# Graph attention layers of a decoder kernel: which operand of the aggregation is stationary, where the softmax weights are scaled, and which way round the result lies

### What is the reference?

```python
def gat_layer(x, adj, W, a_self, a_neigh, b):          # one graph; H, F_OUT = 8, 32; N = 256
    feat = jnp.einsum('nf,hfo->hno', x, W)
    attn_self = jnp.einsum('hno,ho->hn', feat, a_self)
    attn_neigh = jnp.einsum('hno,ho->hn', feat, a_neigh)
    e = attn_self[:, :, None] + attn_neigh[:, None, :]
    e = jax.nn.leaky_relu(e, LRELU_ALPHA)
    e = e + MASK_VAL * (1.0 - adj)[None, :, :]
    alpha = jax.nn.softmax(e, axis=-1)
    out = jnp.einsum('hnm,hmo->hno', alpha, feat) + b[:, None, :]
    out = jnp.transpose(out, (1, 0, 2)).reshape(out.shape[1], -1)
    return jax.nn.elu(out)

def per_graph(x, a):
    h = gat_layer(x, a, W0, a_self0, a_neigh0, b0)
    return gat_layer(h, a, W1, a_self1, a_neigh1, b1)

x = _layernorm(x + attention(x))                       # 4 batches of 256 rows, 256 wide
x = _layernorm(x + jax.vmap(per_graph)(ctx_512, x))    # the rows of x serve as the adjacency
x = _layernorm(x + mixture_of_experts(x))              # 8 experts, 2 of them for each row
```

### What was edited?

In `agg` the operands change places: 32 columns of the features are stationary in one of four column groups of the array, the transposed weights move (128 columns), and one call of `agg` now does four heads by 128 rows, from two units. The order of units changes with it: the first four units are heads 0 to 3 of both row halves. The result lies transposed in PSUM, so the sums of the exponentials can no longer be divided out there: VectorE takes the reciprocals of a unit's two sums right after `gexp`, and GpSimd multiplies the unit's exponentials by them (`scale_p`, two instructions of 128x256 float32) before `turn_p`. The bias and elu are done on transposed tiles, one half of the features at a time, with the bias as a scalar per partition. Layer 0's output is then already as layer 1 reads it, and `turn_h1` with its copy is gone; layer 1's output is turned back by four transposes (`turn_z`), and the sum with the rows of x reads it from PSUM.

```diff
+            def scale_p(n):                                            # GpSimd
+                pool.wait_ge(recip_ready, n + 1)
+                for i in range(2):
+                    ins = nc.gpsimd.tensor_scalar(Pm[:, n % 2, i, :], Pm[:, n % 2, i, :], grv[:, n % 2, i:i + 1], None, ALU.mult)
+                ins.then_inc(p_scaled, 1)
...
             def gexp(gl, q):                                           # ScalarE
                 if n >= 2:
+                    act.wait_ge(recip_ready, n - 1)
...
             def pt_copy(gl, q):
-                if n >= 2:
-                    act.wait_ge(agg_done, n - 1)
+                if n >= 4:
+                    act.wait_ge(agg_done, n // 2 - 1)
...
                 steps(b, 0)
-                misc_copy(h1T[:, :, :], misc, "h1", b)
...
             def graph_out(b):                                          # VectorE
-                dve.wait_ge(h_ready, 4 * b + 4)
-                link(nc.vector.tensor_tensor(res[:, 1], z[:, :, :], x1[:, b % 2], ALU.add))
+                dve.wait_ge(z_turned, b + 1)
+                nc.vector.tensor_tensor(res[:, 1], ps[:, MB, :].rearrange("p (a d) -> p a d", a=2), x1[:, b % 2], ALU.add
+                                        ).then_inc(z_read, 1)
...
-            def elu_in(b, L, it):
-                gl = 2 * b + L
-                dve.wait_ge(agg_done, 8 * gl + 4 * it + 4)
-                link(nc.vector.reciprocal(grv[:, :], psums[:, it, :]))
-                nc.vector.tensor_tensor(z[:, it, :].rearrange("p (h o) -> p h o", h=GH),
-                                        ps[:, MB, 0:D].rearrange("p (h o) -> p h o", h=GH),
-                                        bc(grv[:, :], 2, GO), ALU.mult).then_inc(misc_free, 1)
-                dve.wait_ge(misc_free, use("agg", b, L, it) + 1)
-                link(nc.vector.tensor_tensor(z[:, it, :], z[:, it, :], bvec[:, L, :], ALU.add))
-                nc.vector.tensor_scalar(zm[:, :], z[:, it, :], 0.0, None, ALU.min).then_inc(zneg, 1)
+            def reciprocal(gl, q):
+                n = gl * 8 + q
+                dve.wait_ge(p_ready, n + 1)
+                wait(dve, p_scaled, n - 1)
+                nc.vector.reciprocal(grv[:, q % 2, :], psums[:, q % 2, :]).then_inc(recip_ready, 1)
+
+            def elu_in(gl, g):
+                dve.wait_ge(agg_done, 4 * gl + 2 * g + 2)
+                wait(dve, h_ready, 2 * gl + g)
+                nc.vector.tensor_scalar(zb[:, :], ps[:, MB, S * g:S * g + S], bT[:, gl % 2, g:g + 1], None, ALU.add
+                                        ).then_inc(z_drained, 1)
+                dve.wait_ge(z_drained, 2 * gl + g + 1)
+                nc.vector.tensor_scalar(zm[:, :], zb[:, :], 0.0, None, ALU.min).then_inc(zneg, 1)
...
                     if q < 8:
                         mask_max(gl, q)
+                    if q >= 1:
+                        reciprocal(gl, q - 1)
...
             def features(b, L):                                        # TensorE
-                wait(pe, misc_free, use("feat", b, L))
+                wait(pe, z_drained, 4 * b + 2 * L)
...
                 def turn_p(q):
-                    pe.wait_ge(p_ready, gl * 8 + q + 1)
+                    pe.wait_ge(p_scaled, gl * 8 + q + 1)
...
-                def agg(q):
-                    it, hp = q // 4, q % 4
-                    pe.wait_ge(pt_free, gl * PTU + 2 + q + 1)
-                    for i in range(2):
-                        h = 2 * hp + i
-                        for jt in range(2):
-                            ins = nc.tensor.matmul(ps[:, MB, GO * h:GO * h + GO], PTg[:, q % 2, i, jt, :],
-                                                   feat[:, jt, GO * h:GO * h + GO], start=(jt == 0), stop=(jt == 1))
+                def agg(r):
+                    g, it = r // 2, r % 2
+                    pe.wait_ge(pt_free, gl * PTU + 2 + 2 * r + 2)
...
+                    for jt in range(2):
+                        for i in range(4):
+                            h = 4 * g + i
+                            ins = nc.tensor.matmul(ps[GO * i:GO * i + GO, MB, S * g + P * it:S * g + P * it + P],
+                                                   feat[:, jt, GO * h:GO * h + GO], PTg[:, r % 2, i // 2, i % 2, jt, :],
+                                                   start=(jt == 0), stop=(jt == 1), skip_group_check=True)
...
-                    if q >= 3:
-                        agg(q - 3)
+                    if q >= 4 and q % 2 == 0:
+                        agg(q // 2 - 2)
...
-            def turn_h1(b):
-                turn(ps[:, MB, :], z).then_inc(misc_full, 1)
+            def turn_z(b):
+                pe.wait_ge(h_ready, 4 * b + 4)
+                if b + 1 < B:
+                    pe.wait_ge(feat_in, 2 * b + 3)
+                for it in range(2):
+                    for g in range(2):
+                        ins = nc.tensor.transpose(ps[:, MB, D * it + P * g:D * it + P * g + P], zT[:, g, P * it:P * it + P],
+                                                  ident[:, :])
+                ins.then_inc(z_turned, 1)
...
                     self_neigh(b + 1, 0)
                     features(b + 1, 0)
                     turn_sn(2 * b + 2)
+                turn_z(b)
```

More of the change, by code:

```diff
@@ L50, in bc @@
     return a.to_broadcast(shape)
[L53 to L61, removed]
 def decoder_layer(nc, t, out):
@@ L129, in decoder_layer @@
         mT = carve([64, 2, S], BF16)
+        attnT = carve([P, 2, S])
+        wo = carve([P, 2, D])
         carve = carver(work[:, :])
@@ L132, in decoder_layer @@
         Pm = carve([P, 2, 2, S])
-        PTg = carve([P, 2, 2, 2, P])
+        PTg = carve([P, 2, 2, 2, 2, P])
         Mt = carve([P, 2, S])
         feat = carve([P, 2, D])
-        z = carve([P, 2, D])
-        zm = carve([P, D])
-        ze = carve([P, D])
+        zT = carve([P, 2, S])
+        zm = carve([P, S])
+        ze = carve([P, S])
+        zb = carve([P, S])
         h1T = carve([P, 2, S])
@@ L141, in decoder_layer @@
         orv = carve([P, S])
-        attnT = carve([P, 2, S])
-        wo = carve([P, 2, D])
         x2T = carve([P, 2, S])
@@ L179, in decoder_layer @@
         w0 = sb("w0", [FIN, D])
-        bvec = sb("bvec", [P, 2, D])
+        bT = sb("bT", [P, 2, 2])
         wa0 = sb("wa0", [FIN, 16])
@@ L200, in decoder_layer @@
         nmx = sb("nmx", [P, 2, 2])
-        psums = sb("psums", [P, 2, GH])
-        grv = sb("grv", [P, GH])
+        psums = sb("psums", [P, 2, 2])
+        grv = sb("grv", [P, 2, 2])
         gw = sb("gw", [P, 2, E])
@@ L265, in decoder_layer @@
         mt_full, mt_free = sem("mt_full"), sem("mt_free")
-        misc_full, misc_free = sem("misc_full"), sem("misc_free")
+        feat_full, feat_in = sem("feat_full"), sem("feat_in")
+        z_turned, z_read = sem("z_turned"), sem("z_read")
         t_full, t_free = sem("t_full"), sem("t_free")
@@ L276, in decoder_layer @@
         masked = sem("masked")
-        p_ready = sem("p_ready")
+        p_ready, recip_ready, p_scaled = sem("p_ready"), sem("recip_ready"), sem("p_scaled")
         agg_done = sem("agg_done")
-        zneg, zexp = sem("zneg"), sem("zexp")
+        zneg, zexp, z_drained = sem("zneg"), sem("zexp"), sem("z_drained")
         h_ready = sem("h_ready")
@@ L303, in decoder_layer @@
         out_ready = sem("out_ready")
[L305 to L313, removed]
         def norm_x1(b):
@@ L324, in wait, with unit @@
                 eng.wait_ge(sm, value)
+        def unit(q):
+            return q // 4, (q // 2) % 2, 2 * (q // 4) + q % 2
         def tiles_of(eng, step):
@@ L357, in _ @@
             sp.dma_start(w1g[:, :, :], t["w1g"].rearrange("(k p) n -> p k n", p=P)).then_inc(ld_gat, 16)
-            sp.dma_start(bvec[:, 0, :], t["avec"][4, :].partition_broadcast(P)).then_inc(ld_gat, 16)
-            sp.dma_start(bvec[:, 1, :], t["avec"][5, :].partition_broadcast(P)).then_inc(ld_gat, 16)
+            sp.dma_start(bT[:, :, :], t["bT"]).then_inc(ld_gat, 16)
             sp.dma_start(gw[:, :, :], t["gw"].rearrange("(k p) n -> p k n", p=P)).then_inc(rt_in, 16)
@@ L549, in _ @@
                     windows(b + 2)
+                for q in range(8):
+                    scale_p(16 * b + q)
                 if b >= 1:
                     scatter(b - 1)
+                for q in range(8):
+                    scale_p(16 * b + 8 + q)
                 if b + 1 < B:
@@ L639, in copy_maxima @@
                 nc.scalar.activation(mT[:, b % 2, :], ps[0:64, OB, 0:S // 2].bitcast(BF16), ACT.Copy).then_inc(mt_free, 1)
-            def misc_copy(dst, src, *name):
-                act.wait_ge(misc_full, turned(*name) + 1)
-                nc.scalar.activation(dst, src, ACT.Copy).then_inc(misc_free, 1)
             misc = ps[:, MB, :].rearrange("p (a d) -> p a d", a=2)
@@ L664, in gexp @@
                                                bias=nmx[:, q % 2, i:i + 1],
-                                               accum_out=psums[:, it, 2 * hp + i:2 * hp + i + 1])
```

(94 more changed lines are left out.)

### Where does the old version spend its time?

One profiled execution on the slowest core, in us unless ns is written; L12 is line 12 of the kernel. 1 busy time (PEld: TensorE's weight loads), 2 busy tenths in 40 slices (PEclk: granted clock), 3 DMA queues, 4 the chain that ended last, 5 costly groups with the idle time before them and its releaser, 6 DMA issues.

```text
span 735.1 us, 13856 instructions
## 1 busy us (share of the span) xinstructions
PE 554.0 (75%) x4417; PEld 398.2 (54%) x4418; DVE 424.7 (58%) x1144; ACT 329.7 (45%) x788; POOL 73.7 (10%) x131
## 2 busy tenths in 40 slices
PE   6466856789968589966789878675169999999950
PEld 4232435665746555745655747564157767776740
DVE  5868179725398725499634589365634444444427
ACT  1303425437535337546248467283234545454520
POOL 6000010000010100010200000200201111121112
PEclk9877998769887669989569855565569999999995
DMA  8424113100100040000010082000511101011014
GB/s 233 96 62 128 50 55 115 58 3 2 52 6 0 15 160 2 1 0 1 31 59 1 1 278 66 30 0 4 182 46 39 43 29 43 29 42 30 29 38 156
DMA packets 31516, 40.72 MB, mean 55 GB/s; under 512 B 4308, under 2 KB 26916, under 8 KB 31076
## 3 DMA queue, kind: packets, MB, share of 16 engines
q1 hardware_dynamic: 28216, 33.84, 15.3%
q0 software_dynamic: 1872, 5.13, 2.0%
q10 hardware_dynamic: 1380, 1.12, 0.5%
HBM read 30.75 MB, written 9.20 MB: 54 GB/s over the span
## 4 chain that ended last, share of the span: by engine, by line
PE 51%; DVE 24%; issue 9%; ACT 8%; DMA 4%; SPq 1%; POOL 1%; ACTq 1%; POOLq 0%; DVEq 0%
PE ps L1510 13%; PE ps L1523 6%; PE ps L1387 6%; PE ps L1294 5%; DVE w L858 5%; DVE work L948 3%; DVE work L943 3%; PE ps L1525 3%; PE ps L1375 3%; ACT work L663 2%; PE ps L1339 2%; PE ps L1312 2%; PE ps L1272 1%; DMA KS<-k_parts 1%; ACT w L685 1%
## 5 line engine op out<-in xcount | busy, mean ns | idle before, releaser
L1510 PE MATMUL ps<-work,w 128*128 128x128 f16 x1104 | 97.1, 228 | 0.3 <-issue 0.3
L1387 PE MATMUL ps<-work 128*128 128x32 f32 x512 | 87.6, 325 | 11.5 <-DVE work L958 8.2
L1387 PEld LDWEIGHTS ps<-work 128*128 128x128 f32 x512 | 86.6, 255 | 17.8 <-issue 12.5
L1510 PEld LDWEIGHTS ps<-work,w 128*128 x1104 | 78.7, 99 | 17.8 <-issue 1.3
L776 ACT ACTIVATE work<-ps,b1T 128x128 f32<-128x128 f32 x184 | 52.4, 367 | 77.7 <-PE ps L1510 77.7
L663 ACT ACTIVATE work<-work,nmx 128x256 f32<-128x256 f32 x128 | 63.6, 500 | 32.2 <-DVE nmx L952 32.2
L1134 DVE TENSOR_TENSOR work<-work 128x512 f16<-128x512 f32 x46 | 31.7, 691 | 72.5 <-ACT work L781 72.5
L858 DVE TENSOR_REDUCE w<-ps 128x2 f32<-128x512 f32 (+1 forms) x96 | 63.1, 685 | 13.7 <-PE ps L1229 7.3
L634 ACT ACTIVATE w<-ps 128x512 f32<-128x512 f32 x96 | 54.5, 599 | 31.8 <-PE ps L1274 21.2
L943 DVE TENSOR_TENSOR work<-ps,work 128x512 f32<-128x512 f32 x64 | 43.9, 686 | 39.3 <-ACT work L652 39.0
L1523 PE MATMUL ps<-w,work 128*128 x184 | 61.2, 380 | 1.6 <-issue 0.6
(11 more groups left out here) (195 smaller groups left out, 900.8 us busy)
## 6 DMA issues: line engine op xcount, KB each, us to landing
w<-in_w SPq DMA_DIRECT2D x14, 1024.0 KB, 7.6
work<-x_rows SPq DMA_DIRECT2D x23, 129.0 KB, 2.1
work<-in_w SPq DMA_DIRECT2D x2, 1024.0 KB, 7.3
w<-y_rows SPq DMA_DIRECT2D x8, 256.0 KB, 4.5
q_parts<-w SPq DMA_DIRECT2D x8, 192.0 KB, 2.8
w<-q_parts SPq DMA_DIRECT2D x8, 192.0 KB
w<-in_x SPq DMA_DIRECT2D x4, 256.0 KB, 6.0
w<-q_parts SPq DMA_DIRECT2D x8, 128.0 KB
```

The lines of the kernel that those rows point to most:

```text
L1387: ins = nc.tensor.matmul(ps[:, MB, GO * h:GO * h + GO], PTg[:, q % 2, i, jt, :], feat[:, jt, GO * h:GO * h + GO], start=(jt == 0), stop=(j ...
L1510: ins = nc.tensor.matmul(ps[:, 2 + 2 * par + half, P * f:P * f + P], w[:, k, ws, c0:c0 + P], xp[:, par, k, xs, :], start=(k == 0 and xs == ...
```

### How fast was the old version?

| | |
|---|---|
| median of 3 runs | 738.51 us (736.88 to 739.39) |
| the profiled execution, its own time | 736.92 us |
| its span | 735.1 us |
| mean granted TensorE clock | 0.806 of full speed |
| TensorE matmul busy | 554.0 us (75%) |
| VectorE busy | 424.7 us (58%) |
| ScalarE busy | 329.7 us (45%) |
| GpSimd busy | 73.7 us (10%), 131 instructions |

### Faster or slower?

The kernel needs nearly the same time, 0.39% more.

| | before | after |
|---|---|---|
| median, 13 runs each | 737.78 us (734.59 to 739.85) | 740.34 us (738.42 to 742.48) |
| the profiled execution, its own time (span) | 736.92 us (735.1) | 740.34 us (738.5) |
| mean granted TensorE clock | 0.806 | 0.804 |
| busy: TensorE matmul, VectorE, ScalarE, GpSimd | 554.0, 424.7, 329.7, 73.7 us | 508.3, 424.8, 328.2, 191.2 us |

The ratio is 1.0039, 95% interval 1.0023 to 1.0056: the kernel is slower by 0.4%, although TensorE is busy 46 us less.

A forecast was written before the change was run, and what follows sets the result against it. TensorE was taken to bound the second graph layers, VectorE the first. Second layers -15, tails -7, between layers -10, passes +2, back-transposes +4 and VectorE's reciprocals zero summed to -26 us: 712 us, range 697 to 734.

The forecast's parts named there:

- The aggregation costs 25 us instead of 87.6, and the second layers, which TensorE bounds, give 5 us each: Aggregation priced like the product with the values: 62 us less in eight layers; 5 us reach the end per overlapped second layer.
- -15 for these layers: Three second layers that overlap attention: 5 us each reaches the end, since ScalarE and the exponentials' loop come next.
- -7 for the tails: Last units of the other layers, where aggregations stand one behind another: about -7 us.
- -8 for shorter last aggregations: At each layer's end, a shorter last aggregation takes 1 us off the 1.3 us of exposed passes; +2 in all.
- -10 between layers: Between layers, multiplication, four transposes and copy leave the chain: 2.5 us with their hand-offs, four times, -10 us.
- +4 for the back-transposes: Back-transposes ahead of the next batch cost about 1 us, four times: +4 us.
- The passes hide behind the double buffer: GpSimd's two passes per unit, 0.4 us each, hide inside layers; about 1.3 us is exposed at each layer's end.
- The way to end slower: Second layers: TensorE's clock falls, stretching each by about 12 us, and GpSimd's passes run longer: near 752 us; slower 0.11.

### Why was the prediction wrong?

The forecast was 712 us, 26 us faster; the kernel came out 0.4% slower, 740.34 us. The main cause is the scaling of the exponentials, the reciprocal on VectorE and two GpSimd passes per unit, put between the exponentials and their transposes: it costs 4.7% of the time, about 34.5 us, and eats the 31.6 us that the rest of the change gives. With the scaling left out the kernel took 705.51 us (0.9571 of the kernel before); the scaling alone, added to the kernel before, made it 771.3 us (1.046). Each part has nearly the same price with and without the other: the scaling costs 4.7% under the new aggregation and 4.6% under the old.

- *The aggregation costs 25 us instead of 87.6, and the second layers, which TensorE bounds, give 5 us each.* Right in size: 28.1 us busy, and without the scaling those layers were 3.8, 4.7 and 5.7 us shorter than before the change (46.4, 45.5, 46.5 to 42.6, 40.8, 40.8). But TensorE does not bound the whole of such a layer: in batch 1 the fourth unit's transposes started 23.5 us after the layer's start before the change, after it and without the scaling, and the gain came behind them, 2.1 us by the last unit's transposes and the rest after. Without any scaling the forecast's terms, -15 for these layers, -7 for the tails and -8 for shorter last aggregations, -10 between layers, +4 for the back-transposes, make -36 us; -31.6 was measured, and no run takes the smaller terms apart. Between the layers part was lost where I saw a saving of 2.5 us: in batch 1 the stretch from elu to the next layer's matmuls fell only from 4.6 to 3.6 us, since the next batch's scores stand ahead of them in TensorE's order and wait for a transfer.
- *The passes hide behind the double buffer inside the layers and show 1.3 us at each layer's end, 10 us in all.* This is the step that failed: 34.5 us. By layers of the profiled executions it is 5.3 us in the first layers of batches 0 to 2, 12.5 us in their second layers and 17.9 us in the last batch. A pass took 0.925 us in the median, not 0.4; I priced a multiplication by a scalar per partition by a cast of half the columns. But the length is the smaller error: with passes cut to 0.605 us the kernel still took 735.33 us, and only 0.8% came back.
- *What hides.* In the second layers of the first three batches the passes do hide for a while, as forecast: in batch 1 the transposes of the first five units start no later with the passes than without. In the last batch, with no attention beside it, most of them shows: its two layers grew by 9.1 and 8.9 us, half of the price, where eight pairs of passes take some 15 us a layer. There ScalarE takes its copies, the exponentials and the splitting of expert weights in one order; its copy of the transposed weights waits for the passes, the splitting waits behind the copy, VectorE waits for the splitting and the next unit for VectorE. A second buffer frees the data, not the place in that order. This is read from the timelines and the program's order; no run changed the order. In the very last layer the price rose with the length of the link: 35.6 us with nothing, 36.9 with the wait for the reciprocal alone, 39.7 with the pass alone, 42.3 with the wait and passes of half the length, 44.5 with both at full length.
- *What a layer's end costs.* Not 1.3 but 4.0 to 4.4 us in the three second layers: the next batch's projection stands in TensorE's order behind the last unit's transposes; in batch 1 it begins 2.9 us later and takes 1.1 us longer at a lower granted clock. With the transposes' wait for the reciprocal alone that layer grew by 1.1 of the 4.0 us.
- *The way to end slower: TensorE idles more and its clock falls in the second layers; GpSimd's passes grow beside VectorE.* The kernel did end slower, but not in this way, and by 2.6 us instead of the 14 us of that forecast. Less work did not lower the clock: in batch 1's second layer it was 0.93 before the change and 0.97 with the new aggregation and no scaling. It was 0.90 with the scaling, lower behind waits for passes: transposes after a wait of 2.71 us took 1.12 instead of 0.66 us. Nor did the passes grow: 940 ns in the mean against 925 in the median. How much of the price is the clock's no run shows, as none held it: with passes of half the length the same layer was 0.7 us longer than with full ones, where a product behind a wait of 2.43 us ran at a granted clock of 0.50 and took 2.79 us, against 1.51 us at 1.00 behind a wait of 2.44 us.

How the price divides was measured with the two pieces apart: the transposes' wait for the reciprocal alone cost 0.9% (712.86 us), the passes without that wait 3.4% (731.09 us), though they were longer there (1116 ns in the mean against 940). Moving the passes to VectorE (351 ns each) did not help: 746.54 us. The last batch got 9.1 us back, and the layers before it lost 16.6, as VectorE has its masks and maxima in the same order.

### What carries over to other kernels?

A step that moves from the end of a stage, where it is done once for the result, to the middle of each unit's path is priced by what stands behind it in every engine's program order, not by whether the data has a second buffer; follow one unit through each engine's queue, in the stage with the least other work too. Price an operation on a slow engine from a row of the same operation, and if there is none, give it a wide bound: here the estimate from the nearest row was 0.4 us and the pass took 0.925. When a change has a part that frees time and a part that adds a link, run each alone: here -4.3% and +4.6% stood behind a +0.4% that looked like nothing.

### What did the runs show of the hardware?

- GpSimd's multiplication by a scalar per partition, float32, took 605 ns for 128x128 and 925 ns for 128x256 in the median: 2.5 ns a column on top of some 285 ns (from the two). VectorE did the 128x256 one in 351 ns. The Trainium skill, GPSIMD Engine Reference, section Engine selection, calls an operation with one input on GpSimd roughly line-rate against VectorE; these runs show 2.6 times VectorE's time.
- A pair of passes that began beside a 2.29 us VectorE conversion took 3.37 us instead of 1.83.
- TensorE's mean granted clock was 0.838 without the scaling (busy 492.0 us) and 0.804 with it (busy 508.3 us); on the kernel before it was 0.806, and 0.777 with the scaling added. Leaving out a step that TensorE waits for raised the clock, though TensorE was busy for less time.
- Behind a wait of 2.43 us a product of 32 matmuls took 2.79 us at a granted clock of 0.50 in one execution; at the same place of another, behind 2.44 us, it took 1.51 us at 1.00.
